# Five transfers for a half's stacks, parts from two buffers, a piped third attention, and the shared expert last

### What is the reference?

```
# layer 1: 8 heads of 8 channels along the 256-wide axis, with rotary positions
scores = einsum('bhtc,bhsc->bhts', rope(q), rope(k)) / sqrt(8)
out    = einsum('bhts,bhsc->bhtc', softmax(scores), v)

# layer 2: a decaying sum over the context, averaged over time
K = sigmoid(decay)                      # one number
s_t = K * s_(t-1) + (kv_t @ W_in.T + b_in)
summary = mean_t(s_t @ W_out.T + b_out)
out = layernorm(Z + summary) * gamma + beta

# layer 3: eight experts, the best two per token, and a shared expert
x = x + tanh(g) * (routed(x) + silu(x @ Ws_gate) * (x @ Ws_up) @ Ws_down)
```

### Which lines change?

Five things are changed together:

1. Layer 1: stacks of 72 rows (3 by 3 parts of 8 channels) in place of 64, filled by five transfers a half in place of seven; the rows of ones come by one transfer instead of a fill on GpSimd; the parts have two buffers, are written by two transfers, and their write is put one half later in SyncE's order, behind the next half's loads.
2. Layer 2: the weighted sum of the context is made in the first attention block (matmuls in its last three steps); the third attention makes its summary row once and spreads it by a matmul, and its tiles are a pipeline by single tiles in which three inverse roots of three different tiles are one GpSimd instruction.
3. The last four tiles are routed one by one.
4. Layer 3: routed experts first, then the shared expert, under which the routed rows are gathered, added and stored; `finish` goes, and the shared expert reads its rows where they lie.
5. `WORK` grows from 14760 to 14960.

```diff
-ROUTE = ((0, 4), (4, 4), (8, 4), (12, 2), (14, 1), (15, 1))
-SENDS = {4: (0, 1), 5: (2, 3), 8: (4, 5), 9: (6, 7), 12: (8, 9), 13: (10, 11), 14: (12, 13), 15: (14,)}
+ROUTE = ((0, 4), (4, 4), (8, 4), (12, 1), (13, 1), (14, 1), (15, 1))
+SENDS = {4: (0, 1), 5: (2, 3), 8: (4, 5), 9: (6, 7), 12: (8, 9), 13: (10, 11, 12), 14: (13,), 15: (14,)}
...
 def attention0():
+                        if j == 4:
+                            sp.dma_start(pick_last, d["pick"]).then_inc(ctx_all_in.up(), 16)
+                            sp.dma_start(ctx_all, d["ctx"].rearrange("t p n -> p t n")).then_inc(ctx_all_in.up(), 16)
...
+                        if T - 2 <= i <= T:
+                            sum_context(range(T)[(i - T + 2) * 6:(i - T + 3) * 6])
+                        if i == T + 1:
+                            turn_context()
...
 def attention1():
                     def put_parts(j):
                         sp.wait_ge(split_step.sem, split_step.at(10 * j + 10))
-                        sp.dma_start(qk_parts[j % 2].rearrange("s r b c (h t) -> (b c h) s r t", h=H1), parts
-                                     ).then_inc(parts_out.up(), 16)
+                        for b in range(2):
+                            sp.dma_start(qk_parts[j % 2, b].rearrange("s r c (h t) -> (c h) s r t", h=H1), parts[b * L:(b + 1) * L, j % 2]
+                                         ).then_inc(parts_out.up(), 16)
...
-                        sp.dma_start(q_stack[0:24, u].rearrange("p h t -> p (h t)"),
-                                     q_of[0].unsqueeze(0).to_broadcast([3, C1, H1 * D])).then_inc(stack_in[u].up(), 16)
...
-                        sp.dma_start(k_stack[0:24, u].rearrange("p h t -> p (h t)"), k_of).then_inc(stack_in[u].up(), 16)
-                        sp.dma_start(k_stack[24:48, u].rearrange("p h t -> p (h t)"), k_of).then_inc(stack_in[u].up(), 16)
-                        sp.dma_start(k_stack[48:64, u].rearrange("p h t -> p (h t)"), k_of[0:2]).then_inc(stack_in[u].up(), 16)
+                        for r in range(3):
+                            sp.dma_start(q_stack[3 * C1 * r:3 * C1 * (r + 1), u].rearrange("p h t -> p (h t)"),
+                                         q_of[r].unsqueeze(0).to_broadcast([3, C1, H1 * D])).then_inc(stack_in[u].up(), 16)
+                        sp.dma_start(k_stack[0:KP, u].rearrange("p h t -> p (h t)"),
+                                     k_of.rearrange("r c n -> (r c) n").unsqueeze(0).to_broadcast([3, 3 * C1, H1 * D])
+                                     ).then_inc(stack_in[u].up(), 16)
                         sp.dma_start(no_max[KS:KM, u], d["zero_rows"]).then_inc(stack_in[u].up(), 16)
...
-                        if b == 1 and there(i + 3, T):
-                            put_parts(i + 3)
+                        if b == 0 and there(i + 2, T):
+                            put_parts(i + 2)
...
 def attention2():                       # GpSimd's and VectorE's part of one step, new
+                    def inverse_roots(i):
+                        u, c = i % 2, columns(i)
+                        pool.wait_ge(var_made.sem, var_made.at(i + 3))
+                        nc.gpsimd.tensor_tensor(rstd[:, u, c], var[:, u, c], half[:].to_broadcast([P, c.stop - c.start]), ALU.pow
+                                                ).then_inc(rstd_made.up(), 1)
...
+                    def body(i):
+                        if there(i + 5):
+                            fetch(i + 5)
+                        if there(i + 2):
+                            add_beta(i + 2)
+                        if columns(i):
+                            inverse_roots(i)
+                        for t in SENDS.get(i - 2, ()):
+                            send(pool, t, layer, norm_out.done)
...
+                        if there(i + 2):
+                            add_first(i + 2)
+                        if columns(i - 1) and i > -2:
+                            dve.wait_ge(rstd_made.sem, rstd_made.at(i + 2))
+                        if there(i + 1):
+                            add_summary(i + 1, 1 - u)
+                        if there(i + 2):
+                            add_other(i + 2)
+                        if there(i):
+                            scale(i, 1 - u)
+                        if there(i - 1):
+                            leave_apply(i - 1, 1 - u)
+                        if there(i):
+                            leave(i, 1 - u)
...
 def feed_forward(...):
+                    if shared:
+                        for t in range(T):
+                            fetch(t)
+                    else:
+                        send(pool, T - 1, layer)
...
-            if layer == 3:
-                feed_forward(layer, first=True, shared=True)
-            feed_forward(layer, first=layer != 3)
-        finish()
+            feed_forward(layer)
+        feed_forward(3, shared=True)
```

More of the change, by code:

```diff
@@ L315, in attention0 @@
             zeros = carve(D)
+            ctx_all = carve(T, D)
+            pick_last, geo, geo_in = carve(L), carve(L), carve(L)
+            keep, total, decay_sum = carve(1), carve(1), carve(1)
+            selector = carve(2 * B - 2)
+            summed = carve(D)
             X, Q, GATE, KV, STATE, ND, OUT = 0, 1, 2, 3, 4, 6, 7
@@ L471, in body, with sum_context, turn_context @@
                             turn_out(i - 2)
+                        if T - 2 <= i <= T:
+                            sum_context(range(T)[(i - T + 2) * 6:(i - T + 3) * 6])
+                        if i == T + 1:
+                            turn_context()
+                    def sum_context(tiles):
+                        if 0 in tiles:
+                            pe.wait_ge(proj_out.sem, proj_out.at(2 * T))
+                            pe.wait_ge(ctx_all_in.sem, ctx_all_in.at(2))
+                            pe.wait_ge(ctx_weighed.sem, ctx_weighed.at(1))
+                        for t in tiles:
+                            mm = nc.tensor.matmul(ps[0:B, KV, 0:D], selector[:, B - 2 - 2 * t:2 * B - 2 - 2 * t], ctx_all[:, t, :],
+                                                  start=(t == 0), stop=(t == T - 1))
+                        if T - 1 in tiles:
+                            mm.then_inc(ctx_summed.up(), 1)
+                    def turn_context():
+                        pe.wait_ge(ctx_taken.sem, ctx_taken.at(1))
+                        pe.wait_ge(gate_step.sem, gate_step.at(2 * T))
+                        for k in range(KC):
+                            mm = nc.tensor.transpose(ps[:, GATE, k * B:(k + 1) * B], summed[0:B, k * P:(k + 1) * P], ident[0:B, 0:B])
+                        mm.then_inc(ctx_turned.up(), 1)
                     pe.wait_ge(consts_in.sem, consts_in.at(len(consts)))
@@ L625, in body, with weigh_context, then @@
                             leave_apply(i - 1)
+                        if i == T - 6:
+                            weigh_context()
+                    def weigh_context():
+                        n = [0]
+                        def then(ins):
+                            n[0] += 1
+                            ins.then_inc(step.up(), 1)
+                            dve.wait_ge(step.sem, step.at(n[0]))
+                        dve.wait_ge(keep_made.sem, keep_made.at(1))
+                        dve.wait_ge(ctx_all_in.sem, ctx_all_in.at(2))
+                        nc.vector.memset(selector, 0.0)
+                        then(nc.vector.tensor_scalar(keep, keep, 1.0, None, ALU.add))
+                        then(nc.vector.reciprocal(keep, keep))
+                        then(nc.vector.tensor_copy(geo_in, keep.to_broadcast([P, L])))
+                        then(nc.vector.tensor_tensor_scan(geo, geo_in, ones[:, 0:L], 0.0, ALU.mult, ALU.add))
+                        then(nc.vector.tensor_reduce(total, geo, AX.X, ALU.add))
+                        nc.vector.tensor_scalar(ctx_bias[:], col("b_in", 0, 2), total, None, ALU.mult)
+                        then(nc.vector.tensor_tensor(geo_in, geo, pick_last, ALU.mult))
+                        then(nc.vector.tensor_reduce(decay_sum, geo_in, AX.X, ALU.add))
+                        nc.vector.tensor_scalar(selector[:, B - 2:B], col("batch_of", 0, 2), decay_sum, None, ALU.mult
+                                                ).then_inc(ctx_weighed.up(), 1)
                     nc.vector.memset(zeros, 0.0).then_inc(blank.up(), 1)
@@ L660, in attention1 @@
             xT = carve(KC, P)
-            whole, rest = carve(2, D), carve(2, D)
-            parts = carve(2 * 3 * D // 2).bitcast(BF16).rearrange("p (s r t) -> p s r t", s=2, r=3)
+            whole, rest = carve(D), carve(D)
+            parts = carve(2 * 2 * 3 * D // 2).bitcast(BF16).rearrange("p (u s r t) -> p u s r t", u=2, s=2, r=3)
             q_space = carve(4 * H1 * D // 2)
@@ L1159, in attention2, with there, over_bodies, columns @@
             w_out = att_w[:, 2 * D:4 * D].rearrange("p (k n) -> p k n", k=KC)
[L1160 to L1175, removed]
-            state = carve(KC, B)
```

(147 more changed lines are left out.)

315 lines of the change are left out of this document (109 added, 206 removed).

### What did one profiled run look like?

One profiled execution on the slowest core, in us unless ns is written; L12 is line 12 of the kernel. 1 busy time (PEld: TensorE's weight loads), 2 busy tenths in 40 slices (PEclk: granted clock), 3 DMA queues, 4 the chain that ended last, 5 costly groups with the idle time before them and its releaser, 6 DMA issues. The chain is left out here.

```text
span 1986.4 us, 28555 instructions
## 1 busy us (share of the span) xinstructions
PE 1494.8 (75%) x8025; PEld 1007.3 (51%) x8025; DVE 985.0 (50%) x2763; ACT 516.2 (26%) x1305; POOL 545.5 (27%) x762
## 2 busy tenths in 40 slices
PE   4988485288888885999974533995888888789990
PEld 3766364154555453566644422553556556556550
DVE  4767433276767664111114763223776867542223
ACT  1111032034444443222220000332333333112330
POOL 1233301755575624000013563001123132200006
PEclk9978598589989887899995555997877877689995
DMA  7867543122332323111124111335001010000324
GB/s 242 283 222 275 175 120 95 60 95 85 97 104 87 104 66 102 43 44 48 45 86 136 37 48 53 86 94 169 19 22 34 24 38 20 30 11 22 96 86 132
DMA packets 148966, 180.52 MB, mean 91 GB/s; under 512 B 16241, under 2 KB 133201, under 8 KB 148689
## 3 DMA queue, kind: packets, MB, share of 16 engines
q1 hardware_dynamic: 77040, 88.49, 14.8%
q10 hardware_dynamic: 59488, 56.64, 8.2%
q0 software_dynamic: 12288, 33.57, 5.2%
HBM read 97.11 MB, written 81.53 MB: 90 GB/s over the span
## 5 line engine op out<-in xcount | busy, mean ns | idle before, releaser
L2046 PE MATMUL ps<-ffn_w,work 128*128 (+1 forms) x908 | 338.6, 506 | 10.4 <-DVE work L2153 4.8
L262 PE MATMUL ps<-ident,work 128*128 128x128 f32 x536 | 124.0, 321 | 222.8 <-DVE work L249 111.6
L2158 DVE TENSOR_TENSOR work<-work,ps 128x176 f32<-128x176 f32 (+3 forms) x172 | 72.7, 423 | 323.1 <-ACT work L2092 323.1
L2065 PE MATMUL ps<-ffn_w,work 128*128 (+3 forms) x798 | 216.3, 390 | 2.2 <-ACT work L2102 1.4
L2046 PEld LDWEIGHTS ps<-ffn_w,work 128*128 128x128 f32 x908 | 163.5, 195 | 106.6 <-issue 77.8
L262 PEld LDWEIGHTS ps<-ident,work 128*128 128x128 f32 x536 | 68.0, 155 | 287.2 <-issue 164.6
L982 ACT ACTIVATE ffn_w<-ps 128x512 f32<-128x512 f32 x256 | 147.2, 597 | 180.4 <-PE ps L883 172.9
L254 POOL TENSOR_TENSOR work<-work,half 128x1 f32<-128x1 f32 x144 | 79.9, 563 | 395.7 <-DVE work L243 345.2
L1073 DVE TENSOR_REDUCE work<-ps 128x4 f32<-128x1024 f32 (+1 forms) x160 | 156.7, 998 | 56.7 <-PE ps L870 54.8
L2092 ACT ACTIVATE work<-ps 128x176 f32<-128x176 f32 (+3 forms) x172 | 66.3, 386 | 353.3 <-PE ps L2046 323.5
L1892 POOL DMA_INDIRECT slot_x<-xn,slots x128 | 128.0, 1000 | 100.2 <-DVE slots L1865 44.7
(11 more groups left out here) (227 smaller groups left out, 2515.6 us busy)
## 6 DMA issues: line engine op xcount, KB each, us to landing
work<-slot_x SPq DMA_DIRECT2D x156, 128.0 KB, 2.3
slot_y<-work ACTq DMA_DIRECT2D x156, 128.0 KB, 2.5
slot_x<-work ACTq DMA_DIRECT2D x17, 1024.0 KB, 6.5
slot_y<-work ACTq DMA_DIRECT2D x17, 1024.0 KB, 8.8
work<-qk_parts SPq DMA_DIRECT2D x128, 96.0 KB
ffn_w<-in_up SPq DMA_DIRECT2D x16, 512.0 KB, 4.3
ffn_w<-in_down SPq DMA_DIRECT2D x56, 128.0 KB, 5.1
qk_parts<-work SPq DMA_DIRECT2D x16, 384.0 KB, 3.0
```

What stands on the lines that cost most here:

```text
L262: mm = nc.tensor.transpose(ps[:, bank, at + k * P:at + (k + 1) * P], src[:, k * P:(k + 1) * P], ident[:])
L2046: mm = nc.tensor.matmul(ps[:, bank, 0:n], xT[u][:, k, :], w, start=(k == 0), stop=(k == KC - 1))
L2065: mm = nc.tensor.matmul(ps[:, Y + u, 0:D], hT[u][0:n, k, :], w, start=(k == 0), stop=(k == len(cs) - 1))
```

### What were the times without the change?

| | before |
|---|---|
| median of 3 runs | 1987.17 us (1977.24 to 1991.88) |
| profiled execution, its own time | 1988.23 us |
| span of its profile | 1986.4 us |
| TensorE matmul busy | 1494.8 us (75%) |
| VectorE busy | 985.0 us (50%) |
| GpSimd busy | 545.5 us (27%) |
| ScalarE busy | 516.2 us (26%) |
| HBM traffic over the span | 90 GB/s |

### Faster or slower?

The kernel now needs 5.5% less time.

| | before | after |
|---|---|---|
| median | 1982.2 us (4 runs, 1974.61 to 1991.88) | 1873.47 us (4 runs, 1869.71 to 1875.57) |
| ratio | | 0.9447, 95% interval 0.9397 to 0.9497 |
| span of the profile | 1986.4 us | 1872.6 us |
| TensorE / VectorE / GpSimd busy | 1494.8 / 985.0 / 545.5 us | 1478.1 / 958.8 / 529.4 us |

What follows compares the result with a forecast made beforehand. It took TensorE, held up by stack transfers, to pace the second attention, and GpSimd the third attention's new pipeline. Terms -38 - 49 - 33 + 10 = -110 gave 1877 us, 8 in 10 between 1838 and 1920.

Steps and rivals of the forecast that it cites:

- Third attention: Layer 2's stage: shorter head as the sum moves out (-18), pipelined tiles paced by GpSimd at about 135 us (-31): -49 us.
- End: After layer 3's routing: the final 51.4 us of gather and add run under the shared expert, less new costs: -33 us.
- the exchange: Last routed part starts right behind its routing: 18.75 us before the first transpose, some 12 new; last output about 5.
- First attention: First stage, moving 255 GB/s for 228 us: 2.1 MB more costs up to 8 us, sums some more: +10 us.
- Second attention: Layer 1's stacks: fewer issues and a queue free of GpSimd's split save 32 us, the dropped fill of ones 6: -38.
- The strongest rival named beforehand: Stacks bound by bytes (+55), third attention at old pace (0), first stage +12, end -33: about 2021 us; no chance stated.

### Why the prediction's total held and two of its terms did not

The forecast was 1877 us (1838 to 1920); 1873.5 us were measured, 108.7 less than before. That the total came out so close is luck: by the stretches of the timeline the second attention gave 27 us less than forecast and the other stretches together 31 us more. Two of the four terms, the second attention and the first, rested on a wrong mechanism.

**The main cause.** The third attention and the end. With the third attention alone put back as it was the kernel took 1930.2 us, 56.8 more than the changed one; with the order of the end alone put back 1913.3 us, 39.9 more; with the stacks' part alone put back 1887.3 us, 13.8 more. The three add to 110.5 us, as much as the whole change within the runs' spread. That leaves next to nothing for routing the last four tiles one by one, which no run changed alone.

**Third attention: forecast -49, measured -57 to -58; right in mechanism.** The forecast took its head, which loaded and summed the context with little else running, from 30 us to 12 (-18), and its tiles, worked in lockstep by groups of four, to about 135 us with GpSimd as the pacing engine (-31). Between the last matmul of layer 1's experts and the first tile's matmul 37 us passed before and 15.6 after (-21.5); from there to layer 2's experts 170.4 and 134.3 (-36). GpSimd does pace it in the steps with sends: VectorE waited 25.4 us for its inverse roots, and with one of the two gathers a tile left out the stage was 9.2 us shorter. In the other steps GpSimd waited 18.9 us in all for VectorE to free the gathers' buffers, so there neither engine paces alone.

**End: forecast -33, measured -40 to -41; right in mechanism, the exchange priced too high.** The gather with TensorE idle went under the shared expert. Behind the last matmul 48.7 us remained before (1937.7 to 1986.4) and 2.9 after. For it the routed experts now start right behind their routing; that was counted as 12 us and cost 6.6 (14.1 us from the last routing matmul to the first transpose, 7.4 before). The forecast took layer 2's wait of 18.75 us for it, of which 12 would be new; the wait came out at 13.5 us, and the shared expert had waited 6.9 us in the same place before. (The forecast's own terms, 51.4 less 12 and 5, make 34 and not 33.)

**First attention: forecast +10, measured -1.8; wrong.** The step was: this stage moves 255 GB/s, so the context's 2 MB, now loaded here, cost up to 8 us, and the sums some more. It moved 265 GB/s after the change, in no more time, and with the context's load put back into the third attention it was not shorter (244.9 us against 242.7). A high average rate was read as a limit; the wait that ends last there was never looked up.

**Second attention: forecast -38, measured -11 to -14; this step failed.** The step was: five transfers mean two issues fewer on the queue, and the queue no longer stands still for GpSimd's split, so most of TensorE's 39.8 us of waits go (32 us), and 6 us more with GpSimd's fill of ones at the start. The queue did come free: it stood 102.0 us behind the split before and not at all after, and the context's wait of 3.6 us went. But TensorE's wait for the stacks fell from 36.2 us to 32.4 only. It is a wait for rows to land, not for their issue. In the traces' DMA records the rows of the changed kernel's stacks, packets of 4 KB, came in three at a time for 213.8 of 340 us. With the k stack filled by three transfers again, seven in all with the same bytes, more packets were under way at once and the wait for the stacks vanished behind the start. The kernel took 1879.2 us all the same: ScalarE's wait for the row maxima, which travel through HBM beside the stacks, rose from 11.8 to 60.1 us in its place. With half the bytes in the same five transfers both waits fell and the second attention was 51.3 us shorter. So the stage pays for the landing of the stacks and, hidden right behind it, for the maxima's trip, and fewer issues take away neither. The fill of ones did go, but with the stacks' whole part of the change the first score came only 2.9 us sooner.

The strongest rival named beforehand was that the stacks are bound by bytes, so that 72 rows for 64 land 13% later and cost 55 us. It was right that the bytes count and wrong on their price. A half now brings 64 KB more, yet over 340 us of the loop packets of the stacks were under way for 270.4 us, and for 291.6 us before: two at once for 100.6 us before and for 27.2 us after, three at once for 155.7 and 213.8 us. That fits the transfers, of which two in a half brought 16 rows as two groups of eight before and none does now. Merging the k stack's transfers brought nothing; whether the 8 us of the loop came from the queue's new order, the second buffer or the wider stacks, no run separates.

### What carries over to other kernels?

When a wait names the last of several transfers, ask before merging them whether it is the issues, the bytes, or how many packets are under way at once: the same bytes in another number of transfers and half the bytes in as many, each with the packets counted, tell them apart. A stage whose wait is taken away can show another chain right behind it, so price a wait by a run that removes its cause, not by the sum of its rows. Work that occupies an otherwise idle tail (a gather with no matmuls beside it) is worth nearly its whole length when it goes under another part, and a high transfer rate over a stage doesn't by itself say that more bytes will cost time.

### What did the runs show of the hardware?

- Two megabytes more in a stage that already moved 255 GB/s went in with no loss; it then moved 265 GB/s in the same window of 228 us.
- A transfer of 72 rows, three copies of 24, takes SyncE's queue no longer than one of 24 rows, three copies of eight: 0.69 us, where three q transfers take 2.23 us (timeline of the queue after the change). Three plain transfers of 24 rows took 1.25 us together in the run with seven transfers:

```profile
586.39 2.23 SPq L790 DMA_DIRECT2D work<-qk_parts  x3
588.67 0.69 SPq L792 DMA_DIRECT2D work<-qk_parts  x1
589.40 0.45 SPq L795 DMA_DIRECT2D work<-in_zero_rows  x1
```

- Splitting the k stack's transfer in three added 1056 packets to SyncE's queue, 33 a half, with the same bytes. The queue lines of the two pages, first the changed kernel, then with seven transfers:

```profile
q1 hardware_dynamic: 77732, 90.88, 15.9%
```

```profile
q1 hardware_dynamic: 78788, 90.89, 16.9%
```

  The Trainium skill, "DMA: Bandwidth & Descriptors", section "Why a DMA increments its semaphore by 16 and not by 1", says that a transfer is spread over the largest number of engines up to 16 that divides the slowest dimension of both its sides, and that each of them closes with one count. By that the transfer of 72 rows, read as 3 copies of 24, runs on 3 engines and each of the three plain ones of 24 rows on 12, and 3 x 12 - 3 = 33: the packets agree. The DMA records fit it too, with mostly three of the stacks' 4 KB packets under way at once (213.8 of 340 us) and more than four for 0.4 us; with the k stack's transfer split, more than four were under way for 60.7 us. Which engine carried a packet these records don't tell.
- A packet of 4 KB of the stacks took 0.162 us in the median, one of 2 KB 0.084 us.
- The last packet of an 8 KB write to HBM ended 2.04 us behind its issue with half the stacks' bytes beside it, 3.35 us with all, and 3.91 us with all and the k stack's transfer split in three (medians of 32). The Trainium skill, "DMA: Bandwidth & Descriptors", section "Queues, rings and completion order", says that an engine takes turns between the queues it has work for, a packet at a time; the write's growth fits that, and no run isolates it.
- GpSimd's inverse root of three columns took 0.88 us in the median in one instruction; the page of before has 0.563 us for one column, so three in one save about 0.8 us of its time.
